# Layer 1's last head moved ahead of its first expert mixture, answers gathered in batch order, and the normalization of layer 1's input moved to ScalarE

**Profile.** One profiled execution on the slowest core, in us unless ns is written; L12 is line 12 of the kernel. 1 busy time (PEld: TensorE's weight loads), 2 busy tenths in 40 slices (PEclk: granted clock), 3 DMA queues, 4 the chain that ended last, 5 costly groups with the idle time before them and its releaser, 6 DMA issues.

```text
span 1861.6 us, 33368 instructions
## 1 busy us (share of the span) xinstructions
PE 1642.8 (88%) x11440; PEld 1447.6 (78%) x11440; DVE 1111.1 (60%) x2756; ACT 961.9 (52%) x1685; POOL 1056.5 (57%) x918
## 2 busy tenths in 40 slices
PE   6999998998998898997977888999858789989977
PEld 4777777776887787887867877988848779989866
DVE  4555753554776796664747648856534465656635
ACT  3555552365663655355544545566534355656634
POOL 0000770187486058757770028777788888888860
PEclk9999998999998999998988999999979899999988
DMA  4433435636342112683446773212169964343430
GB/s 135 168 119 120 156 131 182 198 85 187 92 134 74 57 38 91 183 190 74 132 109 194 200 196 62 67 58 100 53 131 234 213 138 80 56 97 60 80 51 12
DMA packets 245841, 220.47 MB, mean 118 GB/s; under 512 B 20784, under 2 KB 215728, under 8 KB 245680
## 3 DMA queue, kind: packets, MB, share of 16 engines
q0 software_dynamic: 64128, 63.75, 16.8%
q1 hardware_dynamic: 95632, 87.47, 16.0%
q10 hardware_dynamic: 85920, 67.12, 11.4%
HBM read 102.38 MB, written 115.88 MB: 117 GB/s over the span
## 4 chain that ended last, share of the span: by engine, by line
PE 37%; POOL 34%; DVE 11%; issue 10%; DMA 4%; ACT 3%; ACTq 0%; SPq 0%; POOLq 0%; DVEq 0%
POOL yk L610 22%; POOL rows_in L569 10%; PE psum L1667 4%; PE psum L1563 4%; PE psum L1574 4%; PE psum L1748 3%; PE psum L1691 2%; PE psum L1625 2%; PE psum L1738 2%; PE psum L1656 2%; DMA xe<-rows_in 2%; PE psum L1774 1%; PE psum L1798 1%; PE psum L1767 1%; PE psum L1727 1%
## 5 line engine op out<-in xcount | busy, mean ns | idle before, releaser
L610 POOL DMA_INDIRECT yk<-rows_out,slots x384 | 586.9, 1528 | 222.4 <-issue 115.8
L569 POOL DMA_INDIRECT rows_in<-sc,slots x384 | 405.1, 1055 | 117.8 <-issue 88.4
L925 ACT ACTIVATE qT<-psum 128x512 f32<-128x512 f32 x256 | 139.8, 595 | 145.6 <-PE psum L1738 140.8
L1389 DVE TENSOR_TENSOR v<-psum,causal 128x512 f32<-128x512 f32 x128 | 87.4, 690 | 196.5 <-PE psum L1748 196.5
L817 ACT COPY xT<-psum 128x512 f32<-128x512 f32 x256 | 144.5, 593 | 99.8 <-PE psum L1729 93.5
L1738 PE MATMUL psum<-ident,xT 128*128 128x128 f32 x1024 | 139.8, 281 | 57.6 <-ACT qT L925 57.4
L1727 PE MATMUL psum<-w_hi,x_hi 128*128 128x512 f32 x384 | 170.6, 444 | 14.7 <-DVE ret L1402 6.6
L1738 PEld LDWEIGHTS psum<-ident,xT 128*128 128x128 f32 x1024 | 119.6, 144 | 73.3 <-issue 66.2
L1667 PE MATMUL psum<-gu,xeT 128*128 x928 | 162.4, 321 | 0.0
L776 ACT COPY xeT<-psum 128x512 f32<-128x512 f32 x116 | 67.9, 586 | 181.9 <-PE psum L1656 181.4
L1729 PE MATMUL psum<-w_hi,x_lo 128*128 128x512 f32 x384 | 153.0, 398 | 0.0
(11 more groups left out here) (182 smaller groups left out, 3420.4 us busy)
## 6 DMA issues: line engine op xcount, KB each, us to landing
xe<-rows_in SPq DMA_DIRECT2D x116, 264.0 KB
rows_out<-ye ACTq DMA_DIRECT2D x116, 256.0 KB, 3.2
rows_in<-gu SPq DMA_DIRECT2D x44, 480.0 KB
sc<-d_xn POOLq DMA_DIRECT2D x32, 256.0 KB, 3.6
rows_in<-sc,slots POOLq DMA_INDIRECT x384
yk<-rows_out,slots POOLq DMA_INDIRECT x384, 3.6
rows_in<-gu SPq DMA_DIRECT2D x11, 432.0 KB, 6.2
xa<-L_attn_X SPq DMA_DIRECT2D x8, 512.0 KB, 5.2
```

The source lines that it names most:

```text
L569: nc.gpsimd.indirect_dma_start(rows_in[layer][part_h], bass.IndirectOffsetOnAxis(ap=slots[layer][b][:, j:j + 1], axis=0), sc[at][:, t, :], ...
L610: nc.gpsimd.indirect_dma_start(back_place(layer, b)[:, t, :], None, rows_out[layer][part_of(b)], bass.IndirectOffsetOnAxis(ap=slots[layer] ...
L925: nc.scalar.activation(dst[:, h * BANK:(h + 1) * BANK], bank[2 + j % 2], ACT.Silu).then_inc(t_tT, 1)
```

**Timings so far.**

| | before |
|---|---|
| median of 3 runs | 1861.12 us |
| the profiled execution's own time | 1863.47 us |
| its span in the trace | 1861.6 us |
| TensorE busy | 1642.8 us (88%) |
| VectorE busy | 1111.1 us (60%) |
| GpSimd busy | 1056.5 us (57%) |
| ScalarE busy | 961.9 us (52%) |
| chain that ended last, by engine | PE 37%, POOL 34%, DVE 11%, issue 10% |
| its largest lines | gathers (L610) 22%, scatters (L569) 10% |
| mean granted TensorE clock | 0.944 of full speed |

**Reference program.**

```python
x  = L0_attn_X                                   # (8, 1024, 128)
xn = layernorm(x)
s  = softmax_attention(xn, W_Q, W_K, W_V)         # layer 0
g  = silu(moe(xn, 8 experts, top 2, no capacity))
x  = x + s * g
xn = layernorm(x)                                # layer 1
s  = retention(xn, 8 heads, rotary, decay 0.96875, group norm)
g  = silu(moe(xn, 32 experts, top 4,
              at most 4096 pairs an expert) + shared_expert(xn))
return x + s * g
```

**Patch.** Layer 1's head of batches 6 and 7 comes ahead of the mixture (1, 0), not behind it. GpSimd gathers layer 0's answers of batches 4 to 7 in one go, ahead of the scatter of batch 3; behind that it scatters batches 4 to 7 and then gathers layer 1's answers of batches 0 to 7. The routing of batches 5 to 7, the expert table of the second half and the slots of batches 4 to 7 are worked out beside the mixture (1, 0). `norm1` moves from VectorE (subtract the mean, multiply by the reciprocal root) to ScalarE (scale and bias), for which VectorE works out `nmr`, minus the mean times the reciprocal root.

```diff
 ORDER = [("A", (0, 1, 2, 3, 4, 5)), ("M", (0, 0)), ("A", (6, 7)), ("L", 0), ("R", (0,)), ("L", 2), ("R", (1,)),
-         ("M", (0, 1)), ("R", (2,)), ("L", 4), ("M", (1, 0)), ("L", 6), ("R", (3, 4)), ("M", (1, 1)), ("R", (5, 6, 7))]
+         ("M", (0, 1)), ("R", (2,)), ("L", 4), ("L", 6), ("M", (1, 0)), ("R", (3, 4)), ("M", (1, 1)), ("R", (5, 6, 7))]
-TRANSFERS = [("S", 0, (0, 1, 2, 3)), ("G", 0, (0, 1, 2, 3)), ("S", 0, (4, 5, 6, 7)), ("S", 1, (0, 1, 2)), ("G", 0, (4, 5)),
-             ("S", 1, (3,)), ("G", 0, (6, 7)), ("G", 1, (0,)), ("S", 1, (4, 5, 6, 7)),
-             ("G", 1, (1, 2, 3, 4, 5, 6, 7))]
+TRANSFERS = [("S", 0, (0, 1, 2, 3)), ("G", 0, (0, 1, 2, 3)), ("S", 0, (4, 5, 6, 7)), ("S", 1, (0, 1, 2)),
+             ("G", 0, (4, 5, 6, 7)), ("S", 1, (3,)), ("S", 1, (4, 5, 6, 7)), ("G", 1, (0, 1, 2, 3, 4, 5, 6, 7))]
-RANKS_R = {0: {5: 0, 6: 1}, 1: {0: 2, 1: 3}, 3: {0: 6, 1: 7}}
-RANKS_M = {(1, 0): {4: 4, 12: 5}}
-ROW_R = {0: (1, 0, 1), 1: (2, 1, 0), 3: (2, 1, 1)}
+RANKS_R = {0: {5: 0, 6: 1}, 1: {0: 2, 1: 3}}
+RANKS_M = {(1, 0): {1: 4, 4: 5, 8: 6, 12: 7}}
+ROW_R = {0: (1, 0, 1), 1: (2, 1, 0)}
+ROW_M = {(1, 0): (16, 1, 1)}
...
-          ("R", 2): [*free(12), ("G", 0, 4), ("G", 0, 5), ("N", 2, 1)],
-          ("L", 4): [("E", 4), ("K", 4)],
-          ("M", (1, 0)): [("E", 5), ("G", 0, 6), ("K", 5), ("G", 0, 7), ("N", 2, 0)],
-          ("L", 6): [("E", 6), ("K", 6)],
-          ("R", 3): [("E", 7), *(("S", 1, PER + j) for j in range(PER))],
-          ("R", 4): [("N", 3, 1), ("N", 3, 0), ("G", 1, 0), *free(8), ("N", 4, 1)],
-          ("M", (1, 1)): [("N", 4, 0), *free(16), ("G", 1, 1)],
-          ("R", 5): [*free(1), ("G", 1, 2), *free(10), ("G", 1, 3), ("N", 5, 1)],
-          ("R", 6): [("N", 5, 0), ("G", 1, 4), *free(6), ("G", 1, 5), ("N", 6, 1)],
-          ("R", 7): [("N", 6, 0), ("G", 1, 6), *free(6), ("G", 1, 7), ("N", 7, 1)]}
+          ("R", 2): [*free(8), ("G", 0, 4), *free(2), ("G", 0, 5), ("G", 0, 6)],
+          ("L", 4): [("E", 4), ("G", 0, 7)],
+          ("L", 6): [("E", 5), ("K", 4)],
+          ("M", (1, 0)): [*free(1), ("K", 5), ("E", 6), ("K", 6), ("E", 7), ("K", 7), *free(3), ("T", 1), *free(3),
+                          *(("S", 1, PER + j) for j in range(PER)), ("N", 2, 1)],
+          ("R", 3): [("N", 2, 0), *free(14), ("N", 3, 1)],
+          ("R", 4): [("N", 3, 0), *free(14), ("N", 4, 1), *free(2), ("G", 1, 0)],
+          ("M", (1, 1)): [("N", 4, 0), *free(8), ("G", 1, 1), *free(14), ("G", 1, 2)],
+          ("R", 5): [*free(12), ("G", 1, 3), ("N", 5, 1), *free(6), ("G", 1, 4)],
+          ("R", 6): [("N", 5, 0), *free(8), ("G", 1, 5), *free(4), ("N", 6, 1)],
+          ("R", 7): [("N", 6, 0), ("G", 1, 6), *free(7), ("G", 1, 7), ("N", 7, 1)]}
...
+            def norm1(b, h):                       # ScalarE
+                if h == 0:
+                    act.wait_ge(ln_nb, b + 1)
...
+                for t in range(h * HALF, (h + 1) * HALF):
+                    nc.scalar.activation(xn1[place1(b)][:, t, :], tx[:, t, :], ACT.Identity, bias=nmr[:, t:t + 1],
+                                         scale=rstd[:, t:t + 1]).then_inc(ln_xn[1], 1)
...
-                ln_norm(1, xn1[place1(b)], tx, h)
+            def norm1(b):                          # VectorE
+
+                if b:
+                    dve.wait_ge(ln_xn[1], NT * b)
+                nc.vector.scalar_tensor_tensor(nmr[:], mv[:, :, 0], -1.0, rstd[:], ALU.mult, ALU.mult).then_inc(ln_nb, 1)
```

More of the change, by code:

```diff
@@ L47 @@
 ORDER = [("A", (0, 1, 2, 3, 4, 5)), ("M", (0, 0)), ("A", (6, 7)), ("L", 0), ("R", (0,)), ("L", 2), ("R", (1,)),
-         ("M", (0, 1)), ("R", (2,)), ("L", 4), ("M", (1, 0)), ("L", 6), ("R", (3, 4)), ("M", (1, 1)), ("R", (5, 6, 7))]
-TRANSFERS = [("S", 0, (0, 1, 2, 3)), ("G", 0, (0, 1, 2, 3)), ("S", 0, (4, 5, 6, 7)), ("S", 1, (0, 1, 2)), ("G", 0, (4, 5)),
-             ("S", 1, (3,)), ("G", 0, (6, 7)), ("G", 1, (0,)), ("S", 1, (4, 5, 6, 7)),
-             ("G", 1, (1, 2, 3, 4, 5, 6, 7))]
-RANKS_R = {0: {5: 0, 6: 1}, 1: {0: 2, 1: 3}, 3: {0: 6, 1: 7}}
-RANKS_M = {(1, 0): {4: 4, 12: 5}}
-ROW_R = {0: (1, 0, 1), 1: (2, 1, 0), 3: (2, 1, 1)}
+         ("M", (0, 1)), ("R", (2,)), ("L", 4), ("L", 6), ("M", (1, 0)), ("R", (3, 4)), ("M", (1, 1)), ("R", (5, 6, 7))]
[5 more added lines that the diff above has]
+ROW_M = {(1, 0): (16, 1, 1)}
 STEPS_R = {0: {(0, 0): ("table", 0, 1), (4, 3): ("mask", 1, 0), (5, 3): ("mask", 1, 1)},
-           1: {(0, 3): ("mask", 1, 3), (1, 0): ("table", 1, 0)},
-           3: {(0, 3): ("mask", 1, 7), (1, 0): ("table", 1, 1)}}
+           1: {(0, 3): ("mask", 1, 3), (1, 0): ("table", 1, 0)}}
 NORMED = {("R", 1): [0], ("R", 2): [1], ("R", 3): [2], ("R", 4): [3], ("R", 5): [4], ("R", 6): [5], ("R", 7): [6]}
@@ L206, in two_layer_block @@
         rstd = sb("rstd", [P, NT])
+        nmr = sb("nmr", [P, NT])
         eps = sb("eps", [P, 1])
@@ L282, in two_layer_block @@
         ln_std = signal("ln_std")
+        ln_nb = signal("ln_nb")
         ln_xn = [signal(f"ln_xn{i}") for i in range(2)]
@@ L637, in mixture_silu @@
                 nc.scalar.activation(half, half, ACT.Silu).then_inc(m_g[layer], 1)
+            def norm1(b, h):
+                if h == 0:
+                    act.wait_ge(ln_nb, b + 1)
+                if before1(b) and h == 0:
+                    act.wait_ge(xn1_out[place1(b)], 16 * before1(b))
+                    act.wait_ge(xT_ps[1], 2 * (b - 1))
+                if b >= 6 and h == 0:
+                    act.wait_ge(xT_ps[0], 2 * B)
+                    act.wait_ge(xn0_out, 16 * B)
+                    act.wait_ge(t_lo, NT * ((2, 3)[b - 6]))
+                for t in range(h * HALF, (h + 1) * HALF):
+                    nc.scalar.activation(xn1[place1(b)][:, t, :], tx[:, t, :], ACT.Identity, bias=nmr[:, t:t + 1],
+                                         scale=rstd[:, t:t + 1]).then_inc(ln_xn[1], 1)
             def back0(b):
@@ L655, in back0 @@
                 yield
+                norm1(b, 0)
                 yield
+                norm1(b, 1)
                 act.wait_ge(x1_ready, 2 * (b + 1))
@@ L709, in beside @@
                     else:
-                        yield from range({"free": of[0], "K": 1, "S": (1, 3)[of[0] % 2]}[what])
+                        yield from range({"free": of[0], "K": 1, "T": 1, "S": (1, 3)[of[0] % 2]}[what])
             def transposed_sb(b, h):
@@ L990, in ln_root @@
                 dve.wait_ge(ln_std, n + 1)
+                if n > B:
+                    dve.wait_ge(ln_xn[1], NT * (n - B))
                 link(nc.vector.reciprocal(rstd[:], std[:]))
@@ L1002, in norm0 @@
                 ln_norm(0, xn0, xa, h)
[L1004 to L1013, removed]
-                ln_norm(1, xn1[place1(b)], tx, h)
+            def norm1(b):
+                if b:
+                    dve.wait_ge(ln_xn[1], NT * b)
+                nc.vector.scalar_tensor_tensor(nmr[:], mv[:, :, 0], -1.0, rstd[:], ALU.mult, ALU.mult).then_inc(ln_nb, 1)
             def router_logits(layer, b):
@@ L1164, in back0 @@
                 ln_root(B + b)
-                norm1(b, 0)
+                norm1(b)
                 yield
-                norm1(b, 1)
                 yield
@@ L1201, in beside @@
                         router_mask(1, *of)
+                        yield
+                    elif what == "T":
+                        router_table(1, *of)
                         yield
@@ L1356, in mixture @@
                         router_values(1, RANKS_M[key][n - first])
+                    if key in ROW_M and n - first == ROW_M[key][0]:
+                        router_row(*ROW_M[key][1:])
                     step(work)
@@ L1710, in mixture @@
                         ranks(1, RANKS_M[key][n - first])
+                    if key in ROW_M and n - first == ROW_M[key][0]:
+                        pe.wait_ge(r_got[1], max(RANKS_M[key].values()) + 1)
+                        expert_row(*ROW_M[key][1:])
+                if key in ROW_M:
+                    pe.wait_ge(r_tab[ROW_M[key][1]], ROW_M[key][2] + 1)
             def project(b, i, j):
```

**Effect.** New time over old: 0.9973, so close to no change.

The changed kernel takes 1852.95 us (median of 20 runs, 1846.56 to 1862.9) against 1858.84 us before (20 runs beside them, 1851.23 to 1864.83): a ratio of 0.9973, with a 95% interval of 0.996 to 0.9986. It is faster, by about 6 us where 41 to 43 were forecast.

What follows compares the result with a forecast made beforehand. The prediction took GpSimd's queue to bound the kernel to the end: start near 1060 us, plus 703 us of queue, plus 56 us behind it, gives 1819. It predicted 1818 us, within 1790 to 1842.

Steps and rivals of the forecast that it cites:

- the sum: End of the kernel: GpSimd's queue starts near 1060 us, runs 703 us to 1763, then 56 us follow, ending at 1819.
- GpSimd's last queue: GpSimd's gapless work to the end: gather of layer 1's batch 0, scatter of batches 4 to 7, seven gathers; 703 us.
- GpSimd still sets the end: End of the kernel: GpSimd's queue stays the bound after the change, ending at 1763 us with 56 us behind it.
- between two engines that both have slack: Normalization of layer 1's input: moving some 2 us a batch from VectorE to ScalarE was left out of the sum.
- start about 995: Mixture (1, 0) on TensorE: started at 958 us before, now behind a 34 us head partly waiting for batch 7's answers.
- TensorE alone would allow less: TensorE's own bound: reaches batch 3's retention about when it did, 1120 to 1130 us; second mixture stops waiting for rows.
- The waits for rows: Both layer 1 mixtures: 54.7 us of waits should go; the first's steps, 3.45 us with waits, become 3.2 us.
- The forecast's way to a slower kernel: First mixture: VectorE's routing holds steps over 5 us, slots past 1110, kernel at 1870 us; chance of slower 0.05.

**Why the prediction was wrong.**

The forecast was 1818 us, by the sum: GpSimd's last queue starts at 1060 us, lasts 703 and is followed by 56. Its direction was right, its size was not: 6 us were gained of some 42. In the trace the queue starts at 1098.7 us, lasts 703 and is followed by 48. So the term that was mis-sized is the start, by 39 us; and what stands behind the start, that GpSimd still sets the end, did not hold either.

**The main cause.** The change has two parts that work against each other. The new order of stages, with the normalization left on VectorE, took 1837.65 us, 23 us less than the kernel before (1860.2 beside it). The normalization on ScalarE gave 15 of them back (1852.95). With it put on ScalarE in the kernel before, and nothing else changed, the kernel got slower by 0.26%. The prediction moved the normalization "between two engines that both have slack" and left it out of the sum. That step failed: slack as a share of the span says nothing about the place where the work is put. It is not the whole miss: the other 20 us, from 1818 to 1837.65, are the new order's own, and the next steps tell where they come from.

ScalarE's program is in order, and inside a retention it evicts what TensorE's next transposes and products need. Here is ScalarE's timeline in the changed kernel, in the retention of batch 0:

```profile
546.65 1.05 ACT L853 ACTIVATE pr<-xT 128x1024 f32<-128x1024 f32 x1
547.60 3.18 ACT L654 ACTIVATE xn<-tx,nmr,rstd 128x128 f32<-128x128 f32 x8
550.80 0.33 ACTq L681 DMA_DIRECT2D d_xn<-xn  x1
551.23 0.39 ACTq L663 DMA_DIRECT2D tx<-L_attn_X  x1
...
552.89 0.63 ACT L639 ACTIVATE yk<-yk 128x512 f32<-128x512 f32 x1 [2.11 <-issue]
553.42 1.06 ACT L945 ACTIVATE qT<-psum 128x512 f32<-128x512 f32 x2
```

The eight activations of the normalization stand for 3.18 us ahead of the next batch's loads, and of the activation of `qT` for which TensorE waits. In the kernel before that activation came at 549.49 us; here it comes at 553.42. On VectorE the same eight tiles took 2.14 us. Of the kernel before, ScalarE's and VectorE's timelines show it:

```profile
549.49 1.07 ACT L925 ACTIVATE qT<-psum 128x512 f32<-128x512 f32 x2
```

```profile
582.43 2.14 DVE L995 TENSOR_SCALAR xn<-tx,mv,rstd 128x128 f32<-128x128 f32 x8
```

What it costs TensorE shows in one group of eight transposes, first in the changed kernel, then with the normalization back on VectorE:

```profile
554.14 1.86 PE L1765 MATMUL psum<-ident,xT 128*128 128x128 f32 x8 [2.21 <-ACT qT L945]
```

```profile
549.88 1.03 PE L1750 MATMUL psum<-ident,xT 128*128 128x128 f32 x8
```

TensorE stands for 2.21 us and then works more slowly: the granted clock was 1.00 of full speed (2.4 GHz) from 546 to 554 us and 0.54 from 554.1 to 556, close to the lower of its two levels (1.2 GHz). The retention of batch 0 holds two such batches. In it TensorE's waits for `qT` are 12.0 us, against 8.8 with the normalization back on VectorE, its busy time is 93.1 us against 88.7, and it ended 8 us later, at 601.2 us against 592.8. All four traces with the normalization on ScalarE have 11.8 to 12.1 us of these waits, all four with it on VectorE 8.4 to 8.8. Part of the cost is the handing over itself: ahead of the second of the two batches ScalarE stood 2.44 us for `nmr` from VectorE.

The Trainium skill gives the price of such an instruction on its page "ScalarE: Activation LUTs", section "What ACT_TABLE_LOAD costs": 186 ns and 0.833 ns an element, 93 ns more for each per-partition operand, and an overlap of 93 ns between neighbours. For 128 elements with both a bias and a scale operand that is an estimate of 479 ns for one and 3.18 us for eight; the trace agrees, with a median of 481 ns and 3.18 us.

**The mixture "start about 995".** This step, from which the queue's start was worked out, failed. The first mixture of layer 1, (1, 0), started at 1026 us, and the first slots, at which GpSimd's last queue starts, came at 1098.7, not 1060. With the normalization back on VectorE they came at 1082.1: some 17 of the 39 us are the normalization's, 22 the new order's.

By the end of batch 1's retention the changed kernel lagged by 10 us, by the normalization. The rest comes from the take-up of layer 0's answers of batches 6 and 7, in which ScalarE and VectorE make layer 1's input of the gathered rows and normalize it. In the old order it ran beside the mixture (1, 0); in the new one it stands in the retention of batch 2 and in a head. With the normalization on VectorE that retention still ended 13.5 us later than before (945.76 us against 932.25). For batch 6 VectorE waits there for a load, ScalarE for VectorE, and TensorE 10.02 us for ScalarE, as the timelines of VectorE, ScalarE and TensorE with the normalization back on VectorE show:

```profile
929.30 0.69 DVE L1150 TENSOR_TENSOR yk<-yk,ts 128x512 f32<-128x512 f32 x1 [5.79 <-DMA ts<-d_s]
```

```profile
935.21 0.30 ACT L627 ACTIVATE std<-mv,eps 128x8 f32<-128x8 f32 x1 [8.36 <-DVE mv L987]
```

```profile
937.57 1.94 PE L1750 MATMUL psum<-ident,xT 128*128 128x128 f32 x8 [10.02 <-ACT qT L926]
```

The head of batches 6 and 7 then waited for the normed input of batch 7, as ScalarE's and TensorE's timelines of the changed kernel show:

```profile
982.61 0.39 ACTq L663 DMA_DIRECT2D tx<-L_attn_X  x1
...
994.20 0.30 ACT L627 ACTIVATE std<-mv,eps 128x8 f32<-128x8 f32 x1 [5.76 <-DVE mv L1006]
994.97 0.49 ACT L654 ACTIVATE xa<-tx,nmr,rstd 128x128 f32<-128x128 f32 x1 [0.47 <-DVE nmr L1031]
...
998.61 0.58 ACT L875 COPY hT<-psum 128x512 f32<-128x512 f32 x1 [0.45 <-ACT xa L654]
```

```profile
986.44 1.07 PE L1809 MATMUL psum<-ident,xn 128*128 128x128 f32 x8 [1.31 <-ACT xeT L889]
999.25 3.62 PE L1817 MATMUL psum<-wr,hT 128*128 128x32 f32 x16 [11.74 <-ACT hT L875]
```

From the load of the batch's input at 982.6 us to the copy that lets TensorE go on are 16 us, and TensorE stands for 11.74 of them. With the normalization on VectorE that wait was 10.49 us, so this part is the order's own.

**"TensorE alone would allow less".** This step failed too, and it is why a better start of the queue alone would not have saved the forecast. TensorE was said to reach batch 3's retention about when it did; its first chunk there came 38 us later (1182.5 us against 1144.7). With half of the last gathers left out the kernel ends at 1828.45 us in the old order (a single run, in which the second mixture still waits 18 us for its rows) and at 1828.9 in the new one, normalization on VectorE in both. So 1818 lay below what either order reached even without half of its last gathers. And with the slots of batches 4 to 7 worked out four steps sooner in the changed kernel the queue ended 14.5 us sooner, and the kernel still took 1854.5 us.

**The waits for rows.** The forecast let 54.7 us of waits for rows in both mixtures go, and shortened the first mixture's steps from 3.45 to 3.2 us by that. But in the kernel before the first mixture had only 10.8 us of them. The second mixture, (1, 1), had 43.9, of which 24.13 stood ahead of its first answers, as TensorE's timeline before shows:

```profile
1368.83 1.11 PE L1656 MATMUL psum<-ident,xe 128*128 128x128 f32 x4 [24.13 <-DMA xe<-rows_in]
```

In the second mixture they fell to 12.4 us, and from the end of the retention ahead of it to its last answers it took 135 us, not 156. In place of part of them it now waits for layer 1's gathered answers: TensorE stood twice, for 4.50 and 5.07 us, behind evictions of ScalarE that had waited for them. In the first mixture the waits for rows rose to 14.4 us, and it gained next to nothing (118 us from its first answers to its last, 121 before). VectorE is busy for 107 us of 138 there, where it was for 89. Whether that work, the waits or both keep the mixture from getting shorter was not told apart.

**Two sums.** By the forecast's own rows the first of the queue's gathers took 67 us (1097.85 to 1165.23), not 63, and the queue before 707, not 703. That it took 703 in the changed kernel (1098.7 to 1802) is luck. The forecast's way to a slower kernel has a slip too: 20 steps of 5 us from 995 end at 1095, and slots past 1110 take 5.75 us a step.

**What was right.** The direction was, though the gain came another way than forecast: not by an earlier queue, but by shorter waits for rows in the second mixture and by last retentions that are held less (328.6 us for the three, not 347.5).

**What to carry to other kernels.**

Find the second bound before you count the gain on the first: leave out half of the work that seems to bind, in the kernel before, and see where it ends. Here that kernel took 32 us less, where the forecast counted on some 42 from a better place for GpSimd's queue alone. Look up in which stage a wait stands before its sum is spent on another: 44 of the 54.7 us here stood in the second mixture. Work moved to an engine with slack is free only where that engine has slack at that moment; on an in-order engine that feeds the critical one, a few microseconds ahead of an eviction can go into the stage and take more with them.

**What was not expected of the hardware.**

A 128x128 activation with a bias and a scale for each partition took 481 ns on ScalarE, where a 128x128 cast without them took 296 ns and a 128x512 activation 629. VectorE ran the same normalization at 341 ns for one tile and 2.14 us for eight in a row, against 3.18 on ScalarE. So the move made the work itself half as long again, besides putting it in a worse place. And a stall of TensorE cost more than its own length: behind 2.21 us of waiting eight transposes took 1.86 us, at a granted clock of 0.54 of full speed, where they took 1.03 without the wait.
